# Natural weights laid out with input features first, first score pairs in score banks, last rotated rows stored by SP, GpSimd's products in pieces

**Profile.** One profiled execution on the slowest core, in us unless ns is written; L12 is line 12 of the kernel. 1 busy time (PEld: TensorE's weight loads), 2 busy tenths in 40 slices (PEclk: granted clock), 3 DMA queues, 4 the chain that ended last, 5 costly groups with the idle time before them and its releaser, 6 DMA issues.

```text
span 1425.2 us, 23330 instructions
## 1 busy us (share of the span) xinstructions
PE 1395.2 (98%) x9260; PEld 999.1 (70%) x9260; DVE 806.6 (57%) x1424; ACT 514.1 (36%) x749; POOL 415.5 (29%) x490
## 2 busy tenths in 40 slices
PE   7999999999999999999999999999999999999999
PEld 6778888878888777454554554544687888888887
DVE  6775445543433576688998998884442232444222
ACT  4542221121111111577777767677321111111110
POOL 3541113763221444533223323231221131121111
PEclk9999999999999999799999999989999999999999
DMA  8347988787465876643243355332056676645653
GB/s 291 156 172 259 349 327 309 258 279 251 177 236 206 235 270 216 176 113 93 73 112 90 79 139 125 71 85 70 15 220 223 237 259 242 245 183 189 240 201 124
DMA packets 78155, 270.66 MB, mean 190 GB/s; under 512 B 14624, under 2 KB 26592, under 8 KB 56544
## 3 DMA queue, kind: packets, MB, share of 16 engines
q1 hardware_dynamic: 58272, 225.90, 45.6%
q0 software_dynamic: 9984, 25.44, 7.1%
q10 hardware_dynamic: 9792, 17.83, 3.8%
HBM read 204.11 MB, written 64.49 MB: 188 GB/s over the span
## 4 chain that ended last, share of the span: by engine, by line
PE 89%; DVE 5%; DMA 2%; ACT 1%; issue 1%; POOL 1%; ACTq 0%; SPq 0%; DVEq 0%; POOLq 0%
PE fb L1457 43%; PE fb L1527 16%; PE po L1660 10%; PE fb L1616 7%; PE fb L1642 7%; PE fb L1579 3%; DVE max_half L1237 2%; PE fb L1502 1%; DMA slot<-slots_scratch 1%; PE fb L1601 1%; ACT probs L1397 1%; PE fb L1495 0%; PE fb L1480 0%; DMA packed<-in_w 0%; DMA qs<-ml 0%
## 5 line engine op out<-in xcount | busy, mean ns | idle before, releaser
L1457 PE MATMUL fb<-xh,slot 128*128 128x512 f32 (+1 forms) x1664 | 529.3, 393 | 5.5 <-issue 2.3
L1457 PEld LDWEIGHTS fb<-xh,slot 128*128 128x128 f32 (+1 forms) x1664 | 309.0, 186 | 75.6 <-issue 3.1
L1457 PE MATMUL fb<-xl,slot 128*128 128x512 f32 (+1 forms) x832 | 324.1, 389 | 0.0
L1397 ACT ACTIVATE probs<-fb 128x1024 f32<-128x1024 f32 (+1 forms) x276 | 253.3, 940 | 108.2 <-PE fb L1579 66.1
L1237 DVE TENSOR_REDUCE max_half<-fb 128x1 f32<-128x512 f32 (+2 forms) x448 | 261.2, 642 | 37.2 <-PE fb L1616 26.6
L1004 POOL TENSOR_TENSOR gs<-gb,gs 128x512 fp32r<-128x512 f32 (+1 forms) x88 | 113.6, 1291 | 524.4 <-ACT gs L1352 524.4
L1527 PE MATMUL fb<-slot,gs 128*128 128x512 f32 (+1 forms) x1020 | 243.3, 394 | 1.8 <-DVE slot L1151 1.8
L1527 PEld LDWEIGHTS fb<-slot,gs 128*128 128x128 f32 (+1 forms) x1020 | 188.6, 188 | 45.5 <-issue 4.4
L1327 ACT ACTIVATE th<-fb 128x512 f32<-128x512 f32 (+1 forms) x88 | 52.5, 596 | 414.4 <-PE fb L1457 408.6
L1457 PEld LDWEIGHTS fb<-xl,slot 128*128 128x128 f32 (+1 forms) x832 | 154.7, 186 | 33.0
L1156 DVE SCALAR_TENSOR_TENSOR ub<-th,fb 128x512 f32<-128x512 f32 (+1 forms) x88 | 60.4, 687 | 199.1 <-ACT th L1327 199.1
(11 more groups left out here) (94 smaller groups left out, 1271.3 us busy)
## 6 DMA issues: line engine op xcount, KB each, us to landing
slot<-slots_scratch SPq DMA_DIRECT2D x141, 1024.0 KB, 5.9
slots_scratch<-slot SPq DMA_DIRECT2D x17, 1024.0 KB, 3.9
slots_scratch<-stage SPq DMA_DIRECT2D x8, 1024.0 KB, 10.5
o_scratch<-osb POOLq DMA_DIRECT2D x32, 256.0 KB, 3.7
ks<-kh_scratch SPq DMA_DIRECT2D x44, 128.0 KB, 5.5
qs<-qh_scratch POOLq DMA_DIRECT2D x88, 64.0 KB, 2.6
v_scratch<-va SPq DMA_DIRECT2D x16, 272.0 KB, 2.9
vq<-v_scratch POOLq DMA_DIRECT2D x16, 272.0 KB, 8.0
```

The lines of the kernel that those rows point to most:

```text
L1397: nc.scalar.activation(pr[g % 2][:, 2 * pair:2 * pair + 2, 0:width], banks[:, a:a + 2, 0:width], ACT.Exp, scale=SCALE).then_inc(ex_ok, 1)
L1457: last = nc.tensor.matmul(bank, w, x, start=i == 0, stop=i == len(pairs) - 1)
```

**Starting point.**

| | before |
|---|---|
| median of 3 runs | 1428.64 us (1424.49 to 1431.35) |
| profiled execution | 1426.98 us, span 1425.2 us |
| TensorE matmuls busy | 1395.2 us, 98% of the span |
| VectorE, ScalarE, GpSimd busy | 806.6, 514.1, 415.5 us |
| mean DMA rate | 190 GB/s |
| mean granted TensorE clock | 0.987 |

**Reference program.**

```python
def dequant_q40(w, s, out_features, in_features):
    msb = w >> 4
    lsb = (w & 15 ^ 8) - 8
    g = jnp.concatenate([msb, lsb], axis=1).reshape(-1, GROUP)   # GROUP = 64
    return (g.astype(s.dtype) * s[:, None]).reshape(out_features, in_features)

def ffn(x):                                    # hidden = 1376
    a = x @ W1.T
    b = x @ W3.T
    return (silu(a) * b) @ W2.T

def attention(x):                              # causal, 32 heads of 16
    xq, xk, xv = (heads(x @ w.T) for w in (wq, wk, wv))
    xq, xk = rotary_pos_emb(xq), rotary_pos_emb(xk)
    scores = where(causal, einsum("bqhd,bkhd->bhqk", xq, xk) * 16 ** -0.5, -1e30)
    return einsum("bhqk,bkhd->bqhd", softmax(scores), xv).reshape(B, T, C) @ wo.T

x = x + 0.5 * ffn(layernorm(x))
x = x + attention(layernorm(x))
x = x + 0.5 * ffn(layernorm(x))
```

**Change tried.** The program lays wq, wk, wv and wo out transposed before the launch. Their units ("prepq") then have no transposes: ScalarE and VectorE read the loaded weights in SBUF instead of a PSUM bank, and a semaphore of their own (split_ok) counts them. The first score pairs of attention take the four score banks in place of the dense ones, and TensorE no longer waits for all dense units ahead of them. The last two rotated query and key pairs are stored by the SP queue in place of ScalarE's. GpSimd's products ahead of the output projection are cut in four, and the first parts of it are placed four steps earlier. In the first pass the packed weights are loaded ahead of the scales, w3's first unit is unpacked and prepared later, a product waits for its own weights alone, and 12 warming matmuls follow the first prepared unit, with 14 in place of 20 at the start.

```diff
-WARM = 20
+WARM = 14, 12
@@ first_pass_units
-    out = [("unpack", 0, 0), ("unpack", 0, 1), ("unpack", 1, 0)] + [("stat", 0, t) for t in range(CT)] + [
-        ("var", 0), ("prep", 0, 0), ("prep", 1, 0)] + [("norm", 0, t) for t in range(CT)] + [
-        ("turn", 0, t) for t in range(CT)] + [("unpack", 1, 1), ("unpack", 0, 2), ("unpack", 1, 2)]
+    out = [("unpack", 0, 0), ("unpack", 0, 1)] + [("stat", 0, t) for t in range(CT)] + [
+        ("var", 0), ("unpack", 1, 0), ("prep", 0, 0)] + [("norm", 0, t) for t in range(CT)] + [
+        ("turn", 0, t) for t in range(CT)] + [("prep", 1, 0), ("unpack", 1, 1), ("unpack", 0, 2), ("unpack", 1, 2)]
...
-        for k, unit in enumerate([("a", ht + 3), ("b", ht + 3), ("a", ht + 4), ("b", ht + 4)]):
+        for k, unit in enumerate([("a", ht + 3), ("a", ht + 3), ("b", ht + 3), ("b", ht + 3)]):
@@ 
-TURNS_AFTER = {0: 22, 1: 16, 2: 8, 3: 1, 4: 14, 5: 14, 6: 8, 9: 0, 10: 9, 12: 4, 14: 21}
+TURNS_AFTER = {0: 22, 1: 16, 2: 8, 3: 0, 4: 14, 5: 14, 6: 8, 9: 0, 10: 9, 12: 4, 14: 21}
@@ stream
-                    body.insert(6 + 10 * i + c4 + c4 // 2, ("prepq", m, c4))
+                    body.insert(6 + 10 * i + 2 * c4, ("prepq", m, c4))
@@ bank_ring
+    at = -sum(1 if UNITS[u][0] == "turnmax" else 2 for u in AHEAD) % (RING - BANKS)
     for u in AHEAD:
         event(u, BANKS)
-    at = 0
+    at = BANKS
@@ schedule
-    prepare = {(QUADS - 3) * NS + 3: 0, (QUADS - 3) * NS + 6: 1, (QUADS - 1) * NS + 3: 2, (QUADS - 1) * NS + 6: 3}
+    prepare = {(QUADS - 3) * NS - 1: 0, (QUADS - 3) * NS + 2: 1, (QUADS - 1) * NS - 1: 2, (QUADS - 1) * NS + 2: 3}
@@ transfers
+def late_pair(u):
+    return PAIR[u[1], u[2], u[3]] >= len(PAIR) - 2
...
-        if u[0] == "qk" and u[4] == 1:
-            continue
+        if u[0] == "qk" and u[4] == 1 and late_pair(u):
+            add(AT["first"] + 1, "qk", u)
@@ natural, prepared
-                "p r c -> p (r c)").bitcast(F32).rearrange("p (o i) -> p o i", o=KC)
+                "p r c -> p (r c)").bitcast(F32).rearrange("p (c o) -> p c o", c=KC)
...
-                return [(to[:, u[2] % 2, part, :], bank(u)[:, :])]
+                return [(to[:, u[2] % 2, part, :], natural(u[1])[:, u[2], :])]
...
-                                bank(u)[:, g * 2 * P:(g + 1) * 2 * P].rearrange("p (m x) -> p x m", x=2)))
+                                natural(u[1])[:, u[2], g * 2 * P:(g + 1) * 2 * P].rearrange("p (m x) -> p x m", x=2)))
@@ sync
                 for w in range(2):
+                    load_packed(w, 0, 2, first_in[w])
                     load_scales(w, 0, HT - 1, scales_in[w])
-                    load_packed(w, 0, 2, first_in[w])
...
+                        elif what == "qk":
+                            _, n, m, g, _ = job[1]
+                            c = PASSES[n][1]
+                            at = c // 2 * C + g * 2 * P
+                            sp.wait_ge(rl_ok, 2 * PAIR[n, m, g] + 2)
+                            for x in range(2):
+                                s = (G_FIRST[job[1]] + x) % GR
+                                for part, far in enumerate(q_far if m == "q" else k_far):
+                                    to = far[at:at + 2 * P, toks(c)].rearrange("(h x i) t -> x h i t", x=2, i=D // 2)[x]
+                                    sp.dma_start(to, gs[s][:, part, :].bitcast(F32)).then_inc(gs_out[s], 16)
@@ gpsimd, "oprep"
-                        nc.gpsimd.tensor_tensor(on[k % 2][:, :, :], on[k % 2][:, :, :], sm[k % 2][:, :, :],
-                                                ALU.mult).then_inc(nm_ok, 1)
+                        for c4 in range(KC):
+                            last = nc.gpsimd.tensor_tensor(on[k % 2][:, c4, :], on[k % 2][:, c4, :], sm[k % 2][:, c4, :],
+                                                           ALU.mult)
+                        last.then_inc(nm_ok, 1)
@@ scalar, "prepq" and the stores
+                        elif u[2] == 0:
+                            i = {"k": 0, "q": 1, "v": 2, "o": 0}[u[1]]
+                            act.wait_ge(nat_in[i], 32 if u[1] == "o" else 16)
...
-                                if entry[0][4] == 1:
+                                if entry[0][4] == 1 and not late_pair(entry[0]):
@@ tensor
-                        if e not in ready:
+                        if e.made and u[0] in ("a", "b"):
+                            if (e, u[0]) not in ready:
+                                ready.add((e, u[0]))
+                                pe.wait_ge(f_free, N["prep", "ab".index(u[0]), u[2]] + 1)
+                        elif e not in ready:
...
-                    elif what == "prepq":
-                        _, m, c4 = u
-                        if c4 == 0:
-                            i = {"k": 0, "q": 1, "v": 2, "o": 0}[m]
-                            pe.wait_ge(nat_in[i], 32 if m == "o" else 16)
-                        for o in range(KC):
-                            last = nc.tensor.transpose(four(u)[:, o, :], natural(m)[:, o, c4 * P:(c4 + 1) * P],
-                                                       ident[:, :])
-                        last.then_inc(f_ok, 1)
...
                     elif kind == "first":
-                        pe.wait_ge(f_free, FIRST_AFTER)
                         scores(0, 0)
...
+                        if ITEMS[i] == ("prep", 0, 0):
+                            warm(WARM[1])
@@ kernel
+    for n in ("in_wq", "in_wk", "in_wv", "in_wo"):
+        arrays[n] = _np.ascontiguousarray(arrays[n].T)
```

More of the change, by code:

```diff
@@ L66 @@
 SLOT_AT = {s: i for i, s in enumerate(SLOTS)}
-PE_KINDS = ("prep", "prepq", "turn", "a", "b", "y", "qk", "v", "o")
+PE_KINDS = ("prep", "turn", "a", "b", "y", "qk", "v", "o")
 def hidden_rows(ht):
@@ L138, in with_turns @@
         stages = [[("stat", n, t)] for t in range(CT)] + [[("var", n)]] + stages
-    units = [i for i, u in enumerate(body) if u[0] in PE_KINDS and u[0] not in ("prep", "prepq")]
+    units = [i for i, u in enumerate(body) if u[0] in PE_KINDS and u[0] != "prep"]
     after = {}
@@ L203 @@
     NUMBER.update(numbers(*kinds))
+SPLIT = numbers("prepq")
 PAIR = {(u[1], u[2], u[3]): i for i, u in enumerate(u for u in ITEMS if u[0] == "qk" and u[4] == 1)}
@@ L278 @@
 STAGED = [(m, g) for m in "kqvo" for g in range(2)]
-STAGED_BY = {(u[1], g): u for u in PE_UNITS if u[0] == "prepq" for m, g in stages_of(u)}
+STAGED_BY = {(u[1], g): u for u in ITEMS if u[0] == "prepq" for m, g in stages_of(u)}
 def slot_count(e, made):
@@ L633, in build @@
         bits_ok, float_ok, deq_ok = sem("bits_ok"), sem("float_ok"), sem("deq_ok")
-        prep_hi, turn_hi = sem("prep_hi"), sem("turn_hi")
+        prep_hi, turn_hi, split_ok = sem("prep_hi"), sem("turn_hi"), sem("split_ok")
         slot_in = [sem(f"slot_in{i}") for i in range(R)]
@@ L659, in build @@
         RING_X = LAST_X[PASS["q", 2]]
-        LAST_PREP = max(N[u] for u in PE_UNITS if u[0] in ("prep", "prepq"))
+        LAST_PREP = max(N[u] for u in PE_UNITS if u[0] == "prep")
         def bank(u):
@@ L835, in _ @@
                             i = STAGED.index(job[1])
-                            sp.wait_ge(f_free, N[STAGED_BY[job[1]]] + 1)
+                            sp.wait_ge(split_ok, SPLIT[STAGED_BY[job[1]]] + 1)
                             sp.dma_start(slots_far[SLOT_AT[job[1]]], stage[i % 2][:, :].bitcast(F32)
@@ L841, in _ @@
                             if m == "o":
-                                sp.wait_ge(f_ok, N["prepq", "k", KC - 1] + 1)
+                                sp.wait_ge(split_ok, SPLIT["prepq", "k", KC - 1] + 1)
                             else:
                                 sp.wait_ge(deq_ok, len([u for u in ITEMS if u[0] == "unpack"]))
-                            sp.dma_start(natural(m), d["w" + m].rearrange("(o p) i -> p o i", p=P)
+                            sp.dma_start(natural(m), d["w" + m].rearrange("(c p) o -> p c o", p=P)
                                          ).then_inc(nat_in[{"k": 0, "q": 1, "v": 2, "o": 0}[m]], 16)
@@ L948, in ones_of_heads @@
                     pool.wait_ge(f_free, LAST_PREP + 1)
+                    pool.wait_ge(split_ok, len(SPLIT))
                     for i in range(2):
@@ L1030, in work @@
                             pool.wait_ge(oh_ok, k + 1)
-                            nc.gpsimd.tensor_tensor(xl[m % 2][:, :, at], on[k % 2][:, :, :],
-                                                    xh[m % 2][:, :, at].bitcast(F32), ALU.subtract).then_inc(ol_ok, 1)
+                            for c4 in range(KC):
+                                last = nc.gpsimd.tensor_tensor(xl[m % 2][:, c4, at], on[k % 2][:, c4, :],
+                                                               xh[m % 2][:, c4, at].bitcast(F32), ALU.subtract)
+                            last.then_inc(ol_ok, 1)
                 pool.memset(ident[:, :], 0.0).then_inc(ident_z, 1)
@@ L1151, in work @@
                             last = nc.vector.tensor_tensor(low, psum, high.bitcast(F32), ALU.subtract)
```

(20 more changed lines are left out.)

**Forecast.** The prediction took TensorE to bound the kernel (1395.2 of 1425.2 us busy) and summed 6 + 4 + 1.5 + 2 = 13.5 us, so 1415 us, 8 times in 10 between 1406 and 1423.

**Outcome.** New time over old: 0.9888, so faster.

The changed kernel takes 1413.24 us (median of 4 runs, 1410.61 to 1413.79); the kernel before took 1429.59 us beside it. The ratio is 0.9888, with a 95% interval of 0.9859 to 0.9916: 1.1% faster.

The account below looks back on a forecast made before the run.

Parts of the forecast that it names:

- the largest term: Second FFN pass: removing 64 transposes from TensorE saves some 7.5 us, less 1.5 us lost, 6 us net.
- way to a slower kernel: Full DMA queues deliver weight slots late, TensorE waits 7.5 us and more, clock costs another 6 us: about 1436 us; slower 0.05.
- The transposes: Second FFN pass: 64 transposes at about 0.12 us each go, some 7.5 us; 1.5 us lost, 6 us net.
- keep their copies and subtractions: Second FFN pass: ScalarE and VectorE still do these, out of SBUF, and have room: 3.46 and 4.40 of 10 us busy.
- The full DMA: Second FFN pass: DMA share 1.02 at 419 GB/s, no room; quieter stretches follow, so 1.5 us let be lost.
- The start: Program start: unpacking the second matrix later and a first product waiting for its own weights alone save perhaps 1.5 us.
- The entry to attention: Some 6 us lost to slow clock; stores on SP and first scores waiting for their own banks alone return 4 us.
- the wait that the forecast named: Start of attention steps: TensorE waits 1.73 us for exponentials behind ScalarE's stores of rotated rows, 1.22 us for one.
- The end of attention: GpSimd's last product takes 2.39 us; four pieces sum to about the same but start four steps earlier: 2 us.

**Why the time was right and the sum was not.**

**The main cause.** The kernel became faster because TensorE stands still for less time at the start of the program, and runs for less time at half clock there and at both ends of attention; not because 64 transposes left it. With only the start undone the kernel took 1419.05 us in place of 1413.24 us, 5.8 us more. With only the attention parts undone it took 1418.39 us, 5.2 us more. With the transposes put back, and the units that split the weights at their old distances, it took 1412.23 us, no more at all. The clock is the larger part: its mean of 0.987 costs 18.5 us of the 1425.2 us before, and 0.993 costs 9.9 us of the 1411.8 us after, which is 8.6 of the 13.4 us between the two profiled executions.

**The total.** Forecast were 1415 us out of a gain of 13.5 us; measured were 1413.24 us, a gain of 16.4 us by the medians of that comparison (1429.59 less 1413.24). That the total came out well is luck: the largest term brought nothing, and the start brought more than three times its own. The 1436 us that the forecast gave its way to a slower kernel are not the sum of the terms it states: 1415 us, 7.5 us of waits and 6 us of slow clock make 1428.5 us.

**The transposes (6 us net forecast, none measured).** Their price was right: a run of eight took 1.03 us, so 64 cost some 7.5 us, and with the old distances the kernel took 1404.13 us without them and 1412.23 us with them. The failed step was the sentence that ScalarE and VectorE "keep their copies and subtractions" and "have room". They had room by busy time, but each works through its list in order. The change also set the units that split each weight into its high and low part further apart, so the keys' last split came later and with it the store of the two stage buffers, issued 51.7 us after the pass's first transposes in place of 47.0 us. ScalarE then stood 14.16 us for those buffers, VectorE 10.26 us for ScalarE, and the normalized tile that TensorE needed lay behind that in VectorE's list: TensorE stood 4.80 us, and the clock fell to a mean of 0.83 over the 20 us around it, which is another 3.4 us. That took the 7.5 us back. In the kernel before, ScalarE's longest wait for the store was 6.5 us, and TensorE did not wait. With the old distances restored and the transposes left out the pass took 134.5 us in place of 141.8 us, and the kernel 1404.13 us. The full DMA, to which the forecast had charged 1.5 us, was a part of it only as the time that a store takes to land; TensorE's longest wait for a weight slot in the changed kernel's trace was 1.7 us, in a later pass. The way to a slower kernel that the forecast named, late weights and a slower clock behind them, thus came in another form: late stage buffers.

**The start (1.5 us forecast, 4.8 us in the traces, 5.8 us in the run that undid it).** The mechanism was right, the size too small. The forecast took 1.5 us out of waits of 3.4 us for unpacked weights and 2.2 us for a normalized tile. The first of these alone fell to 0.7 us; the second stayed, at 2.1 us. The first product starts 2.75 us earlier (17.40 us in place of 20.15 us); by the next pass's first transposes, at 103.2 us in place of 108.0 us, waits for unpacked and split weights further on had gone too. Up to there TensorE stood still for 11.5 us before and for 6.2 us after.

**The entry to attention (4 us forecast, 5.0 us in the traces).** The forecast named two causes: the stores on SP, and the score banks with the wait ahead of them. The banks alone undone cost nothing (1412.72 us). The stores go with the difference: with ScalarE issuing them again TensorE waits 2.98 us in one piece, and the entry took 95.8 us. In the three traces where ScalarE stores it took 95.8 to 97.7 us, in the seven where SP does 89.1 to 93.5 us. Most of the difference is half clock and not the wait: the wait itself is 1.88 us in the changed kernel's trace and was 1.73 us before, while the slow stretch shrank from about 17 to about 7 us. How the stores lengthen it is not shown; the wait that the forecast named is not needed for it, for with all attention parts undone TensorE waited only 0.3 us for exponentials and 1.4 us for VectorE, and the clock was at half for 17 us.

**The end of attention (2 us forecast, 4.4 us in the traces).** It was credited to the earlier place, for a product of 2.39 us at 993.82 us that was taken for the last (one of 2.37 us starts at 999.76 us). The place alone, undone, cost nothing (1413.17 us), and most of the gain lay near 950 us, where the kernel before had its slow stretch. With GpSimd's products and the subtractions behind them whole, at the old steps, the kernel took 1416.12 us, and a row maximum that takes 0.175 us stood 2.04 us, to the very end of a GpSimd subtraction of 2.36 us; TensorE waited 1.23 us and the clock fell to 0.53 over the next 10 us. With pieces of 0.7 us the same instruction took 0.41 us at most. The Trainium skill, in "SBUF — State Buffer", section "SBUF: two separate sides", says that VectorE and GpSimd share one pair of SBUF ports, that a VectorE instruction with two SBUF inputs needs it against a GpSimd instruction that reads SBUF, and that whoever holds it keeps it for its whole instruction. The trace agrees: this VectorE instruction has two inputs in SBUF, and both end within 0.02 us of each other (936.22 plus 2.36 and 936.56 plus 2.04). The pieces thus take the wait of 1.23 us away, in every trace. The larger part of the 4.4 us is the fall of the clock behind it, and that is a matter of the execution: with all attention parts undone the same wait came back, the clock stayed at full, and the end took 118.7 us, as in the changed kernel.

**What stays open.** The stores and the pieces cost 3 us each when undone alone, and 5.2 us when undone with the rest; each ratio is known to about 0.3%, 4 us, so how the 5 us divide is not shown by the medians, and the traces show it only for single executions, whose slow stretches differ. The start undone and the attention parts undone add up to 11.0 us of the measured 16.4 us by the medians, and to some 15 us by the ratios to the kernel before beside each; the rest is within that uncertainty. By the ratios each undone part looks 1 to 3 us dearer than by the medians, and the transposes put back would cost 2 us, which is within the interval. The parts of the start were undone together only.

**What to carry to other kernels.**

Before work is taken off the engine that sets the time, follow the in-order lists of the engines that fed on it: a buffer's store that the old order had covered may become a wait there, and a wait passes from list to list until it reaches the bound engine. Price a wait of TensorE with the slow clock behind it, as a range: here waits of 0.9 to 3 us were followed by 7 to 17 us at half clock in some executions and by none in others. Busy shares would not have shown any of this; the line's "idle before" does.

**What the runs showed of the hardware.**

- The same code at the same place got very different clocks. In five executions with the same instructions at the entry to attention TensorE's longest wait there was 0.87 or 0.88 us; in three the clock stayed at 1.00 (89.1 to 89.5 us), in two it was at half for about 7 us (91.7 and 92.5 us). The Trainium skill, in "TensorE: Matmul & The Clock Gate", section "What's actually happening", says that the monitor behind the clock does not start with the kernel, so that the point of change varies from run to run. The five executions agree that the clock varies from run to run; that a fall stays away altogether is more than the section says.
- Only two levels show where a stretch lies wholly inside one: 0.50, that is 1.2 GHz, from 580 to 595 us of the kernel before, and 1.00, 2.4 GHz, elsewhere. TensorE was busy throughout those 15 us (5.00 of 5 us in each row), and the clock stayed where it was.
- A GpSimd instruction of 2.36 us held a VectorE instruction of 0.175 us for 2.04 or 2.05 us, to its own end, in all three executions with whole products.
- Four pieces on GpSimd cost 2.80 us where one product costs 2.39 us, and the kernel is still not slower for them.
